# Attention block: probs x v in two groups of four chunks, and reciprocals of most heads taken in columns by way of three transfers

### Which function is being tuned?

```python
x = x + _L0_conv_ref(_gn(x), Wq, bq, Wkv, bkv, Wp, bp)      # group norm of 32 groups first
x = x + _L1_conv_ref(_gn(x), qkv_w, qkv_b, proj_w, proj_b)
# each layer, per image and head (D = 32, T = 1024), all in float32:
attn = softmax(einsum('bhct,bhcs->bhts', q, k) * SCALE, axis=-1)
out  = einsum('bhts,bhcs->bhct', attn, v)
out  = conv1x1(out, Wp, bp)
```

### Which lines change?

Probs x v of chunks 7 (of the head before), 0, 1 and 2 goes behind chunk 3, and that of 3 to 6 behind chunk 7. For most heads ScalarE copies the denominators to SBUF, a transfer lays them out as 128 x 8, VectorE takes the reciprocal there, and two more transfers (through DRAM) bring it back over 128 x 256; product and split of such a head come one head later. The transpose of the maxima uses the other bank and waits for the head two back to be finished. The projections are cut into thirds, and the tables move. In the last two heads GpSimd makes the sums, not VectorE, and at the end all four pieces of the last projection are made after the last head and added by VectorE.

```diff
-LAST_SUMS = [6, 6, 6, 5, 6, 5, 6, 4]
+LAST_SUMS = [6, 6, 6, 5, 6, 5, 5, 3]
...
-AV_AT = {1: (-2, -1), 3: (0, 1), 5: (2, 3), 7: (4, 5)}
-LEFT = 2
+AV_AT = {3: (-1, 0, 1, 2), 7: (3, 4, 5, 6)}
+LEFT = 1
+SCORE_FIRST = (0, 4)
...
-DEN_AT, TRANSPOSE_AT, EVAC_MAX_AT, INVERT_AT, NORMALIZE_AT = 3, 2, (2, 1), [(4, 0), (5, 0)], (5, 1)
-HIGH_OUT_AT, LOW_OUT_AT = (6, 0), (6, 1)
+DEN_AT, TRANSPOSE_AT, EVAC_MAX_AT = 3, 2, (2, 1)
+FINISH_SOON = {"invert": [(0, (4, 0)), (0, (5, 0))], "product": [(0, (5, 1))], "high": [(0, (6, 0))], "low": [(0, (6, 1))]}
+FINISH_FAR = {"copy": [(0, (4, 0))], "columns": [(0, (5, 1))], "product": [(1, (1, 1))], "high": [(1, (2, 0))],
+              "low": [(1, (2, 1))]}
...
+def far(i, h):
+    return h != HEADS - 1 and not (i == ITERS - 1 and h >= HEADS - 3)
...
+            def denominators_to_columns(i, h):
+                n = fars_before(i, h)
+                sp.wait_ge(den_copied, n + 1)
+                wait(sp, cols_done, n)
+                sp.dma_start(den_cols[:, :], den_rows[0:P:D, :].rearrange("j (p e) -> j p e", e=DEN_COLS)).then_inc(den_in, 16)
+            def inverse_to_rows(i, h):
+                n = fars_before(i, h)
+                sp.wait_ge(cols_done, n + 1)
+                wait(sp, rden_in, 16 * n)
+                sp.dma_start(inverse.rearrange("(p e) -> p e", e=DEN_COLS), inverse_cols[:, :]).then_inc(inverse_out, 16)
+            def inverse_back(i, h):
+                n = fars_before(i, h)
+                sp.wait_ge(inverse_out, 16 * (n + 1))
+                wait(sp, product_done, HEADS * i + h)
+                sp.dma_start(rden[:, :], inverse.rearrange("(j o t) -> j o t", j=QUARTERS, o=1).broadcast_to((QUARTERS, D, TQ))
+                             ).then_inc(rden_in, 16)
...
+            def invert_columns(i, h):
+                n = fars_before(i, h)
+                dve.wait_ge(den_in, 16 * (n + 1))
+                wait(dve, inverse_out, 16 * n)
+                nc.vector.reciprocal(inverse_cols[:, :], den_cols[:, :]).then_inc(cols_done, 1)
...
@@ transpose_max @@
                 pe.wait_ge(max_done, m + 1)
                 if prev:
                     pe.wait_ge(*prev)
+                if m >= 3:
+                    pe.wait_ge(head_done, m - 2)
@@ times_values @@
                     wait(pe, head_done, n - 1)
+                    if not (n == 0):
+                        pe.wait_ge(max_evac, HEADS * ITERS if n == HEADS * ITERS - 1 else n + 2)
@@ body of TensorE @@
+                            if c in SCORE_FIRST:
+                                score(i, h, c, u)
                             for ahead, k in max_pieces(first, h, c, u):
...
-                            if not (no_maxima(i, h) and c % 2 == 0 and HALVES * (h - HEADS + 2) + c > 0):
+                            if c not in SCORE_FIRST:
                                 score(i, h, c, u)
```

More of the change, by code:

```diff
@@ L136, in max_pieces, with head_back, finishing, shares @@
     return [(p // UNITS - h, p % UNITS) for p in range(pieces_sent(step), pieces_sent(step + 1))]
-def at_step(table, part, where):
-    return [k for k, steps in table.items() if steps[part] == where]
+def far(i, h):
+    return h != HEADS - 1 and not (i == ITERS - 1 and h >= HEADS - 3)
+def head_back(i, h, back):
+    n = HEADS * i + h - back
+    return (n // HEADS, n % HEADS) if n >= 0 else None
+def at_step(table, part, where):
+    return [k for k, steps in table.items() if steps[part:part + 1] == (where,)]
+def finishing(what, first, last, h, where):
+    found = []
+    for back in (2, 1):
+        later, dens_in = back - 1, h - (back - 1)
+        if first and dens_in < 1:
+            continue
+        soon = dens_in == 0 or (last and dens_in == HEADS - 1)
+        table = FINISH_SOON if soon else FINISH_LATER if last and dens_in > HEADS - 3 else FINISH_FAR
+        found += [(back, n) for n, at in enumerate(table.get(what, ()))
+                  if at == (later, where)]
+    return found
+def shares(table, where):
+    return [(k, n, len(steps[0])) for k, steps in table.items() for n, at in enumerate(steps[0]) if at == where]
 def attention_blocks(nc, x, w, bias, group_avg, ident, out):
@@ L179, in attention_blocks @@
         rden = sb("rden", [P, TQ])
+        den_rows = sb("den_rows", [P, TQ])
+        den_cols = sb("den_cols", [P, DEN_COLS])
+        inverse_cols = sb("inverse_cols", [P, DEN_COLS])
+        inverse = nc.dram_tensor("inverse_denominators", (T,), F32, kind="Internal").ap()
         head_out = sb("head_out", [P, 2, 2, TQ], F32R)
@@ L244, in attention_blocks @@
         sum_done = sem("sum_done")
-        last_sum = sem("last_sum")
         den_mm = sem("den_mm")
         rden_done = sem("rden_done")
+        den_copied = sem("den_copied")
+        den_in = sem("den_in")
+        cols_done = sem("cols_done")
+        inverse_out = sem("inverse_out")
+        rden_in = sem("rden_in")
         head_done = sem("head_done")
@@ L259, in wait, with fars_before, nears_before @@
                 eng.wait_ge(s, value)
+        def fars_before(i, h):
+            return sum(far(a, b) for a in range(ITERS) for b in range(HEADS) if HEADS * a + b < HEADS * i + h)
+        def nears_before(i, h):
+            return HEADS * i + h - fars_before(i, h)
         def head_rows(h):
@@ L295, in no_maxima, with head_before @@
             return i == ITERS - 1 and h >= HEADS - 2
+        def head_before(i, h, back):
+            return (i, h - back) if h >= back else (i - 1, HEADS + h - back)
         def half_tile(buffer, t, u, rows=slice(0, P)):
@@ L413, in body @@
                 for h in range(HEADS):
[L414 to L417, removed]
+                    ahead = (i, h + 3) if h + 3 < HEADS else (i + 1, h + 3 - HEADS)
+                    if ahead[0] < ITERS and ahead[1] > 0:
+                        load(*ahead)
                     if h + 1 < HEADS:
@@ L421, in body @@
                         shift(i + 1, 0)
+                    done = head_back(i, h, 2)
+                    if done and far(*done):
+                        regroup(*done)
+                    back = head_back(i, h, 1)
+                    if back and far(*back):
+                        denominators_to_columns(*back)
+                    if ahead[0] < ITERS and ahead[1] == 0:
+                        load(*ahead)
+                    if back and far(*back):
+                        inverse_to_rows(*back)
+                        inverse_back(*back)
+                    elif back and h == 0:
+                        regroup(*back)
+                    if last and h == HEADS - 1:
+                        regroup(i, h - 2)
+                        regroup(i, h - 1)
                     if h == HEADS - 1 and not last:
                         take_values(i, 0)
[L424 to L432, removed]
                     if last and h == 3:
@@ L448, in _ @@
                 body(i)
[L449 to L456, removed]
+            for n, k in enumerate(LAST_ORDER):
+                sp.wait_ge(res_done, 4 * (ITERS - 1) + n + 1)
                 store((ITERS - 1) % IMAGES, k)
@@ L506, in body @@
             def body(i, last):
-                for h in range(HEADS - 2 if last else HEADS):
+                for h in range(HEADS):
                     n = HEADS * i + h
@@ L586, in head_out_high, with copy_denominators @@
                 nc.scalar.copy(head_out[:, h % 2, 0, :], acc[h % 2][:, 0:TQ]).then_inc(head_high, 1)
+            def copy_denominators(i, h):
+                n = fars_before(i, h)
+                act.wait_ge(den_mm, HEADS * i + h + 1)
+                wait(act, den_in, 16 * n)
+                nc.scalar.copy(den_rows[:, :], acc[h % 2][:, TQ:2 * TQ]).then_inc(den_copied, 1)
             def first_keys():
@@ L618, in body @@
                                 if c <= sums_of(*before[1:]):
-                                    wait(act, *sum_ready(*before[:2], max(c, 1)))
+                                    wait(act, sum_done, sums_before(*before) + max(c, 1))
                                 else:
@@ L623, in body @@
                                                  scale=SCALE).then_inc(exp_done, 1)
[L624 removed]
+                            for k in at_step(LATE_AT, 1, (h, c, u)):
                                 evac(i, k, i // IMAGES, None)
                             if not last:
[L627 removed]
+                                for k in at_step(EARLY_AT, 1, (h, c, u)):
                                     evac(i + 1, k, (i + 1) // IMAGES, v_next)
@@ L632, in body @@
                                             normalize(i + 1, half, (i + 1) % IMAGES, a)
-                            if (c, u) == HIGH_OUT_AT and (h > 0 or not first):
-                                head_out_high(*((i, h - 1) if h > 0 else (i - 1, HEADS - 1)))
+                            for back, _ in finishing("copy", first, last, h, (c, u)):
+                                copy_denominators(*head_before(i, h, back))
```

(162 more changed lines are left out.)

58 lines of the change are left out of this document (20 added, 38 removed), and 28 rows, old and new, of tables (EARLY_AT, OUT_AT).

### What does the profiler show before the change?

How to read it: one execution, slowest core, us unless ns; L and a number is a source line. 1 busy time by engine, 2 the same in 40 slices (tenths; PEclk the granted TensorE clock), 3 DMA queues, 4 the chain that set the end, 5 groups by cost and what they waited for, 6 DMA issues and landing times.

```text
span 585.7 us, 11188 instructions
## 1 busy us (share of the span) xinstructions
PE 551.1 (94%) x4130; PEld 338.9 (58%) x4130; DVE 461.1 (79%) x796; ACT 345.5 (59%) x667; POOL 473.0 (81%) x231
## 2 busy tenths in 40 slices
PE   3988999999999999999999999899999999999996
PEld 3755544566766565466666566456665556555454
DVE  4497797678788898769778888788777788887786
ACT  4415465756666555766666645775666555665772
POOL 3505788979999998989999999889899999989700
PEclk9998998999999999999999999999999999999999
DMA  7440222223332332333313333331223432333002
GB/s 296 99 97 21 56 55 53 47 67 72 73 73 81 84 74 55 72 74 73 70 42 86 95 73 73 73 73 33 56 60 99 120 72 55 78 92 85 19 20 91
DMA packets 23302, 43.74 MB, mean 75 GB/s; under 512 B 5840, under 2 KB 14288, under 8 KB 23248
## 3 DMA queue, kind: packets, MB, share of 16 engines
q1 hardware_dynamic: 23152, 42.76, 29.5%
q10 hardware_dynamic: 96, 0.26, 0.2%
HBM read 4.33 MB, written 2.10 MB: 11 GB/s over the span
## 4 chain that ended last, share of the span: by engine, by line
PE 75%; DVE 15%; ACT 4%; issue 3%; DMA 2%; POOL 0%; SPq 0%; DVEq 0%; ACTq 0%
PE score_q L951 20%; PE acc L977 19%; PE score_t L934 16%; PE misc L1005 11%; DVE max_part L679 7%; DVE rden L699 5%; PE acc L994 4%; ACT probs L622 2%; DVE qk L798 1%; PE acc L1005 1%; DMA probs<-in_w 1%; ACT xn_hi L576 1%; DVE acc L707 1%; PE score_t L1005 1%; PE score_q L934 1%
## 5 line engine op out<-in xcount | busy, mean ns | idle before, releaser
L679 DVE TENSOR_REDUCE max_part<-score_q 128x1 f32<-128x512 f32 x512 | 329.1, 677 | 101.0 <-PE score_q L951 100.3
L622 ACT ACTIVATE probs<-score_t 128x512 f32<-128x512 f32 x496 | 280.1, 598 | 195.8 <-PE score_t L934 190.7
L518 POOL TENSOR_TENSOR psums<-psums,probs 128x1024 f32<-128x1024 f32 x154 | 367.2, 2385 | 20.8 <-ACT probs L622 0.7
L951 PE MATMUL score_q<-k_stack,q_stack 96*128 96x512 f32 x512 | 219.7, 434 | 11.6 <-DVE max_part L679 9.4
L934 PE MATMUL score_t<-q_stack,k_stack 97*128 97x512 f32 x496 | 202.6, 410 | 5.3 <-ACT probs L622 5.2
L951 PEld LDWEIGHTS score_q<-k_stack,q_stack 96*128 96x128 f32 x512 | 96.8, 190 | 88.8 <-issue 36.2
L977 PE MATMUL acc<-probs,v_now 128*32 128x256 f32 x2048 | 138.1, 387 | 0.0
L934 PEld LDWEIGHTS score_t<-q_stack,k_stack 97*128 97x128 f32 x496 | 94.5, 191 | 38.9 <-ACT probs L622 25.6
L518 POOL TENSOR_TENSOR psums<-probs 128x1024 f32<-128x1024 f32 x30 | 71.6, 2386 | 38.7 <-ACT probs L622 36.1
L977 PEld LDWEIGHTS acc<-probs,v_now 128*32 128x32 f32 x2048 | 53.7, 109 | 64.1 <-issue 37.6
L699 DVE RECIPROCAL rden<-acc 128x128 f32<-128x128 f32 x62 | 58.5, 946 | 1.8 <-PE acc L994 1.8
(11 more groups left out here) (134 smaller groups left out, 405.6 us busy)
## 6 DMA issues: line engine op xcount, KB each, us to landing
q_stack<-qk_hi SPq DMA_DIRECT2D x64, 128.0 KB, 2.3
k_stack<-qk_hi SPq DMA_DIRECT2D x62, 128.0 KB, 2.4
attn<-head_out SPq DMA_DIRECT2D x124, 64.0 KB, 2.0
q_stack<-qk SPq DMA_DIRECT2D x32, 128.0 KB, 2.4
k_stack<-qk SPq DMA_DIRECT2D x32, 128.0 KB, 2.4
v_now<-v_next SPq DMA_DIRECT2D x6, 512.0 KB, 3.1
xs<-in_x SPq DMA_DIRECT2D x4, 512.0 KB, 6.0
probs<-in_w SPq DMA_DIRECT2D x4, 512.0 KB, 5.9
```

The source lines that it names most:

```text
L518: nc.gpsimd.tensor_tensor(total, probs[:, 0, :] if a == 1 else total, probs[:, a, :], ALU.add).then_inc(sum_done, 1)
L622: nc.scalar.activation(probs[:, c, HALF * u:HALF * u + HALF], score_bank(i, h, c, u)[:, :], ACT.Exp, scale=SCALE).then_inc(exp_done, 1)
L679: nc.vector.tensor_reduce(max_part[:, h % 2, k:k + 1], score_q[(UNITS * h + k) % MAXBANKS][:, :], AX_X, ALU.max, negate=True).then_inc(max ...
L951: nc.tensor.matmul(score_q[g % MAXBANKS][:, :], q_stack[0:PARTS, slot, P * c:P * c + P], k_stack[0:PARTS, slot, HALF * u:HALF * u + HALF], ...
```

### What were the times without the change?

| | value |
|---|---|
| median of three runs | 590.22 us |
| profiled execution, its own time | 587.47 us |
| span of the profile | 585.7 us |
| TensorE busy | 551.1 us, 94% |
| VectorE busy | 461.1 us, 79% |
| ScalarE busy | 345.5 us, 59% |
| GpSimd busy | 473.0 us, 81% |
| chain that ended last | TensorE 75%, VectorE 15%, ScalarE 4% |

### Did it help?

The kernel now needs 11.4% more time.

The changed kernel takes 657.85 us (656.28 to 658.75, 4 runs), against 589.99 us before (4 runs on both sides). The ratio is 1.1143, with a 95% interval of 1.1113 to 1.1173: 68 us slower, and outside the range that was forecast.

A forecast was written before the change was run, and what follows sets the result against it. TensorE was taken to bound the kernel: 590.2 - 21 - 3 + 14 + 0.5 = 580.7 us with all of the wait paid, taken as 577 because freed VectorE meets part of it; range 563 to 594.

The forecast's parts named there:

- TensorE bounds the kernel, and the transpose gets a new wait for VectorE: TensorE busy 94% of the span; transpose of the maxima after chunk 2 waits 0.5 us in 28 heads, 14 us.
- the strongest way to a slower kernel: VectorE three products behind at each transpose: some 1.1 us in 28 heads, kernel 597 us; slower given 0.24.
- Two groups fewer per head save 21 us: Regrouping of probs x v on TensorE: 64 groups fewer over 32 heads, at 0.33 us each, 21 us less.
- The price of changing over: Each group on TensorE costs 1.00 + 0.43 - 0.24 - 2 x 0.43 = 0.33 us for changing over.
- The reciprocals lie mostly off the path: Reciprocals leaving VectorE, 58.5 us busy, free at most some of TensorE's 9.4 us of waits before maximum products.
- a freer VectorE: TensorE's waits for VectorE before maximum products, 9.4 us, shrink by about 3 us.
- GpSimd hides part of the wait: GpSimd's adds, subtractions and root take some 125 us per iteration, so none falls much below 126; hides part of the 14 us.

### Why was the prediction wrong?

The main cause of the 68 us is that the finish of a head (product, high and low part) was put off behind three transfers into the head two later, where TensorE's transpose waits for it. With that finish moved up by one chunk, and nothing else, TensorE's wait before the transposes fell from 43.4 to 4.4 us and the kernel from 657.85 to 621.34 us. With no transfers at all and the finish within the next head it took 612.83 us. The rest of the loss is the groups of four, as they work beside reciprocals on VectorE: with groups of two in that last kernel it took 589.39 us, the same as before the change. In this order, 45.0 and 23.4 us make up the whole loss, and what else the change moved (the tables, the pieces of the projections, the end) costs nothing that was measured, taken together. In another order the shares differ, since the two act on each other.

- **TensorE bounds the kernel, and the transpose gets a new wait for VectorE.** Right, and the wait was put in the right place: behind the reduction of the last maximum product and a subtraction. Its size was the step that failed. The forecast counted one reduction and the subtraction ahead of the transpose and took 0.5 us in 28 heads, 14 us; the trace has 43.4 us in 26, 1.67 us each, more even than the 1.1 us that the forecast named as the strongest way to a slower kernel, with three reductions. In one head VectorE comes out of the group of four with nothing reduced in advance, and from there it has six reductions of about 0.6, the combination of the maxima (0.16), the product (0.34) and the low part (0.34) to do: from 338.84 to 343.21 us. TensorE's own work in that time covers all but 1.39 us of it. An earlier place in VectorE's order was enough to take nearly all of it away (43.4 to 4.4 us). The Trainium skill ("PSUM — Partial Sum Buffer", PSUM bank collisions raise a hardware error) says to guard PSUM by bank and quadrant and not by address; by that rule the transpose has to wait although its columns are not those of the product. No run here lets the two meet.

- **Nothing was put down for the clock.** The mean granted clock fell from 0.990 to 0.938, about 41 us of full speed not granted instead of 6 (estimates from the mean clock and the span). After TensorE had stood idle for 3.81 us in one head, the next group of four took 3.57 us at a granted clock of 0.50, the lower of the two levels (1.2 GHz), against 1.86 us at 1.00 (2.4 GHz) elsewhere. So that stall was paid for a second time, with 1.71 us, in the products behind it. The forecast counted waits only.

- **The transfers were taken as free.** The forecast put no time on them. SyncE issues in order: the denominators of one head stood behind a regrouping that waits for the last output projection, and the way back of another's reciprocals behind the six loads for the next iteration. Heads of 24.7, 27.0 and 22.9 us came of the first. Putting the transfers first took 10.3 us off alone (one run) and 14.6 us with the early finish (621.34, one run, to 606.78), but made the loads late (13.6 us of waiting); with the reciprocal of the head at the loads back on VectorE the kernel took 595.74 us. Nor are the transfers short where the chain of waits of the changed kernel runs through all three of them:

```profile
191.78 1.83 DMA den_cols<-den_rows
...
193.87 3.35 DMA inverse_denominators<-inverse_cols
...
197.24 4.10 DMA rden<-inverse_denominators
```

Elsewhere in that chain the first takes 1.81 to 1.86 us, the one to DRAM 1.88 to 2.71 and the one back 4.64 to 5.14; together they are about 6% of it. The Trainium skill ("DMA: Bandwidth & Descriptors", Anatomy of one DMA — SWDGE (gpsimd) path) gives, for transfers that GpSimd issues, a fixed part of about 2.0 us, most of it the receipt of the write. These are issued by SyncE: the first lies near that figure, the one back from DRAM well above it.

- **Two groups fewer per head save 21 us.** The price of changing over was right: a group of four takes 1.86 us, the product behind it 0.43 instead of 0.24, and a chunk by itself 0.43, so 1.86 + 0.43 - 0.24 - 4 x 0.43 = 0.33 us, as for a group of two. That saving it shortens the kernel was wrong. With no transfers, groups of four take 23.4 us more than groups of two (612.83 and 589.39), where the sum had them 21 us faster. With four in a row TensorE gives VectorE and ScalarE nothing for 1.9 us; between groups it can ask for a maximum every 0.47 us, with the score product beside it, and VectorE takes 0.6 us to reduce one. TensorE's waits for VectorE are 23.1 us in 59 places instead of 8.5 in 25, its weight loads wait for VectorE in 140 places instead of 65, and the clock is 0.963 instead of 0.988 (about 23 and 7 us not granted, estimates). Of the 20.7 us between the two profiled spans (610.4 and 589.7), 10.0 are idle time of TensorE and 10.7 busy time, though groups of four are two fewer per head. How the 44 us between the forecast gain and the measured loss divide among these was not measured, and the number of banks for maxima, three, was not varied.

- **The reciprocals lie mostly off the path.** Wrong for groups of four, and open for groups of two. With groups of four and every reciprocal on VectorE (612.83 us), 56 of TensorE's 59 waits for a maximum bank, 21.9 of 23.1 us, end within 3 us of the start of a reciprocal. With most reciprocals in columns, and finish and transfers mended (595.74 us), these waits are 10.2 us in 29 places and the kernel is 17 us faster. The two differ in the place of the finish and in SyncE's order as well, so the 17 us are not the reciprocals alone. Groups of two with mended transfers were not tried. The 3 us that the forecast took off for a freer VectorE did not come either: in the changed kernel TensorE waited 15.2 us before maximum products, where it had waited 9.4.

- **GpSimd hides part of the wait.** It did not set the pace: it waits for ScalarE 34.0 us before its adds, where it had waited 0.7 us before the change. The forecast put its work at 126 us of each iteration, and eight heads take 155 to 157 us, from one transpose to the one eight heads on.

### What carries over to other kernels?

When work of a slower engine is put off, look for what waits for its last step, and count what stands ahead of that step in that engine's order from the moment it last ran dry; the waiting engine is held for what of that sum its own work does not cover, and not for the last step alone. Longer runs of one kind of work on the bounding engine save changing over, but here ScalarE ran dry in them, and between them TensorE waited more for VectorE. A transfer costs its own time and what stands ahead of it in its issuing engine's order, so before adding one, go through that order wait by wait.

### What did the runs show of the hardware?

The lower clock came right behind the stalls: in the stretch from 250.0 to 253.5 us TensorE was busy for 1.12 us and the mean granted clock was 0.75, and in the group behind it, from 253.6 to 257.2 us, it was 0.50 with TensorE busy throughout (windows of the kernel after: start and end, length, busy us and instructions of TensorE, its loads, VectorE, ScalarE and GpSimd, granted clock, DMA share, GB/s):

```profile
250.00:253.50 3.50, 1.12 (x2) 0.50 (x2) 1.90 (x4) 0.00 (x0) 2.60 (x2) 0.75 0.15 29
253.60:257.20 3.60, 3.60 (x33) 1.42 (x33) 2.14 (x6) 0.60 (x1) 0.00 (x0) 0.50 0.62 143
...
301.80:303.60 1.80, 1.80 (x36) 1.11 (x40) 1.35 (x3) 1.21 (x3) 1.66 (x2) 1.00 0.26 59
```

Behind a stall of 3.81 us in that stretch the one group of four took 3.57 us, 1.71 us more than the 1.86 us at full clock.
